# A hybrid block in float32: the first states on the other engines, two low parts moved, five sine batches, and the last biases ahead of the normalisation

## What was changed

- States: their sums go to banks T instead of O, so that the first `values` no longer waits for them. The first state (a product with a flag and the block mask) moves from VectorE to GpSimd, with masks made by ScalarE. The second state of a pair is no longer added up on GpSimd; TensorE adds its fresh part by one more product in `from_states`. The scores 4 to 7 go behind the output projection, and three groups of `keep_busy` shrink or go.
- Feed-forward: the low parts of two hidden groups go from VectorE to GpSimd, which reads a whole copy that ScalarE makes; weight parts are issued in another order, and the fourth low part of the down weights comes before those of the next weights.
- Attention B: the features of q's first group go ahead of the squares, at half the width; the second low part of the others' hidden units goes behind the first differences; four batches of sines become five (4, 4, 3, 3, 2 heads), and the last one's mixing products have half the width.
- Last feed-forward: its four bias products go ahead of the wait for the normalised input, in place of four `keep_busy` products.

```diff
-STATE_SUMS, STATE_FIRST = 6, 7
+STATE_SUMS = 6
...
+LAST_K = 6
 WARM_START, WARM_LAST = 2, 9
 
-K_HALVES = [(0, HKV // 2), (HKV // 2, HKV)]
+BATCHES = [(0, 0, 4), (0, 4, 8), (1, 0, 3), (1, 3, 6), (1, 6, 8)]
...
-    pool.wait_ge(s["state_aged"], 1)
-    pool.tensor_tensor(state[:, 1], state[:, 1], u_own, ALU.add).then_inc(s["states_made"], 1)
+    def first_state(sl, raw, flag):
+        pool.tensor_tensor(state[:, sl], raw, flagged[:, flag:flag + 1, :].broadcast_to([P, KT, P]), ALU.mult).then_inc(s["states_made"], 1)
+
+    pool.wait_ge(s["flagged"], 2)
+    pool.wait_ge(s["state_chain"], STATE_SUMS)
+    first_state(0, raw_oth[:], 1)
     pool.wait_ge(s["out_hi"], 1)
     pool.tensor_tensor(out_lo[:], out_f[:], low(out_hi[:]), ALU.subtract).then_inc(s["out_lo"], 1)
-    pool.wait_ge(s["state_aged"], 2)
-    pool.tensor_tensor(state[:, 2], state[:, 2], cst[:, C_BLOCK:C_BLOCK + P].unsqueeze(1).broadcast_to([P, KT, P]),
-                       ALU.mult).then_inc(s["states_made"], 1)
+    first_state(2, raw_own, 0)
...
-    pool.wait_ge(s["state_aged"], 3)
-    pool.tensor_tensor(state[:, 3], state[:, 3], u_oth, ALU.add).then_inc(s["states_made"], 1)
...
+    def hidden_low(i):
+        pool.wait_ge(s["h_hi0"], i + 1)
+        pool.wait_ge(s["h_whole"], i + 1)
+        _, ms, cols_ = hidden_group("0", i)
+        pool.tensor_tensor(h_lo_own[:, ms, :], h_whole[:, i, :].rearrange("p (m n) -> p m n", m=2), low(h_hi[:, ms, cols_]),
+                           ALU.subtract).then_inc(s["h_lo0p"], 1)
+
     up_low(3)
-    for i in range(3):
-        down_low(i)
+    down_low(0)
+    hidden_low(0)
+    down_low(1)
+    hidden_low(1)
+    down_low(2)
     pool.wait_ge(s["xn1o"], 1)
+    down_low(3)
     wb_low(0)
-    down_low(3)
     wb_low(1)
...
+    for flag in range(2):
+        act.activation(flagged[:, flag, :], cst[:, C_BLOCK:C_BLOCK + P], ACT.Copy, scale=cst[:, C_FIRST + flag:C_FIRST + flag + 1]).then_inc(s["flagged"], 1)
...
-    act.wait_ge(s["state_chain"], STATE_FIRST)
+    act.wait_ge(s["states_made"], 1)
     aged(1)
-    act.activation(state[:, 2], raw_own, ACT.Copy, scale=cst[:, C_FIRST:C_FIRST + 1]).then_inc(s["state_aged"], 1)
...
+    def hidden_whole(i):
+        ps, _, _ = hidden_group("0", i)
+        act.activation(h_whole[:, i, :], ps, ACT.Relu).then_inc(s["h_whole"], 1)
+
     hidden("0", 0)
     weights_high(3)
+    hidden_whole(0)
+    weights_high(4)
     hidden("0", 1)
-    weights_high(4)
     attended(2)
     attended(3)
     weights_high(5)
+    hidden_whole(1)
     hidden("0", 2)
...
-    for f in (1, 2, 0):
+    for f in (1, 0, 2):
...
-    hidden("0o", 1)
     act.wait_ge(s["norm_sq"], 1)
     act.activation(rs_y[:, 0:48], rs_t[:, 0:48], ACT.Ln).then_inc(s["norm_log"], 1)
     act.wait_ge(s["norm_log"], 1)
     act.activation(rs_y[:, 0:48], rs_y[:, 0:48], ACT.Exp, scale=-0.5).then_inc(s["norm_root"], 1)
+    hidden("0o", 1)
     load_table("trig_and_small")
...
-        return O[sl // 2][:, (sl % 2) * D:(sl % 2) * D + D].rearrange("p (g n) -> p g n", g=KT)
+        return T[sl // 2][:, (sl % 2) * D:(sl % 2) * D + D].rearrange("p (g n) -> p g n", g=KT)
...
-    st.wait(dve)
-    st.done(dve.scalar_tensor_tensor(out=state[:, 0], in0=raw_oth[:], scalar=cst[:, C_FIRST + 1:C_FIRST + 2], in1=blocks,
-                                     op0=ALU.mult, op1=ALU.mult))
-    assert st.n == STATE_FIRST
...
-    decayed(8)
     for t in range(2):
         residual(t)
         statistics("x1_ready", x1[t], t, t + 1)
-    inverse_std(2, range(2), lambda: decayed(9))
+    inverse_std(2, range(2), lambda: decayed(8))
     normalise("1", x1, range(2))
-    decayed(10)
-    decayed(11)
+    for i in range(9, 12):
+        decayed(i)
     split_lo("1", KT, slice(0, OWN), features(O[0]))
     part(3)
     dve.wait_ge(s["dn_in"], 16)
     part(4)
-    hidden_rest(dve, "0", 0)
     part(5)
     attended_low(2)
     attended_low(3)
-    hidden_rest(dve, "0", 1)
...
-    second_residual(0)
-    second_residual(1)
     for t in range(2):
+        second_residual(t)
         dve.wait_ge(s["sd_ready"], 5 + t)
...
-    hidden_low("0o")
-
     nm = Count(s["norm_chain"])
     h, y, u = rs_h[:], rs_y[:], rs_t[:]
     dve.wait_ge(s["squares_ready"], 1)
...
     phases(0)
-    differ(0, 0)
+    differ(0)
     phases(1)
-    differ(0, 1)
-    differ(1, 0)
-    differ(1, 1)
-    mixes(0, 0)
-    mixes_turned(0, 0)
-    mixes(0, 1)
-    mixes_turned(0, 1)
-    mixes(1, 0)
-    mixes_turned(1, 0)
-    mixes(1, 1)
-    mixes_turned(1, 1)
+    differ(1)
+    hidden_rest(dve, "0o", 1)
+    for i in range(2, len(BATCHES)):
+        differ(i)
+    for i in range(len(BATCHES)):
+        mixes(i)
+        mixes_turned(i)
...
-            pe.wait_ge(s["v_ready"], SLOTS)
+            pe.wait_ge(s["state_chain"], STATE_SUMS)
...
-        pe.wait_ge(s["v_ready"], sl + 1)
+        pe.wait_ge(s["v_ready"], 2 * (sl // 2) + 2)
         for g in range(KT):
             c0 = (sl % 2) * D + g * P
-            ins = pe.matmul(O[sl // 2][:, c0:c0 + P], k_dec[:, sl, g * P:(g + 1) * P], v_blocks(sl, g * HG, (g + 1) * HG),
+            ins = pe.matmul(T[sl // 2][:, c0:c0 + P], k_dec[:, sl, g * P:(g + 1) * P], v_blocks(sl, g * HG, (g + 1) * HG),
...
-        if i == 0:
-            pe.wait_ge(s["state_chain"], STATE_SUMS)
...
-        pe.wait_ge(s["states_made"], 1 if sls[0] < 2 else 3)
+        first, u = sls[0], u_own if sls[0] < 2 else u_oth
+        pe.wait_ge(s["state_aged"], 1 + first // 2)
         pe.wait_ge(s["q_dec"], 2)
-        for sl in sls:
-            ins = pe.matmul(pv_out(sl, g), state[:, sl, g, :], q_dec[:, g, QSLICE[sl]], start=False, stop=sl == sls[-1])
+        pe.matmul(pv_out(first, g), state[:, first, g, :], q_dec[:, g, QSLICE[first]], start=False, stop=False)
+        pe.matmul(pv_out(first + 1, g), u[:, g, :], q_dec[:, g, QSLICE[first + 1]], start=False, stop=False)
+        ins = pe.matmul(pv_out(first + 1, g), state[:, first + 1, g, :], q_dec[:, g, QSLICE[first + 1]], start=False, stop=True)
         ins.then_inc(s["o_ready"], 1)
 
     scores(2)
     scores(3)
-    keep_busy(T[0], 2)
...
-    for f in range(4, 8):
-        scores(f)
...
-    keep_busy(O[0], 2)
+    for f in range(4, 8):
+        scores(f)
     pe.wait_ge(s["x1_ready"], 2)
     part(3)
     values(8)
-    keep_busy(O[0], 4)
+    keep_busy(O[0], 2)
+    transposes("1", O[0], (0, 1), 0)
     values(9)
     from_states((2, 3), 0)
-    transposes("1", O[0], (0, 1), 0)
-    keep_busy(O[1], 2)
+    keep_busy(O[1], 1)
...
-        up_biases((0, 1))
+        if n_hi == "0":
+            up_biases((0, 1))
...
-        pe.wait_ge(s[f"h_lo{k}"], m // 2 + 1)
+        if k == "0" and m // 2 < BY_POOL:
+            pe.wait_ge(s["h_lo0p"], m // 2 + 1)
+        else:
+            pe.wait_ge(s[f"h_lo{k}"], m // 2 + 1 - (BY_POOL if k == "0" else 0))
...
     up_block("0", 2)
     part_product(4)
+    part_scale(5)
     up_block("0", 3)
+    part_product(5)
     values(10)
     values(11)
     from_states((2, 3), 1)
-    part(5)
     up_biases((2, 3))
     pe.wait_ge(s["up_lo"], 4)
     up_block("0", 4)
+    part(6)
     up_block("0", 5)
-    part(6)
+    part_scale(7)
     pe.wait_ge(s["o_lo"], 4)
     tok(A_OUT[2][:, 0:D], oT_hi, oT_lo, tile(2), out_hi, out_lo, 0, D).then_inc(s["attn_out"], 1)
+    part_product(7)
     up_block("0", 6)
-    part_scale(7)
     up_block("0", 7)
-    part_product(7)
 
     pe.wait_ge(s["x1_ready"], 3)
     for m in range(6):
         if m % 2 == 0:
             pe.wait_ge(s["dn_lo"], m // 2 + 1)
         down("0", 0, m)
-    for m in range(4):
+    for m in range(2):
         down("0", 1, m)
-    others_transposes()
     pe.wait_ge(s["dn_lo"], 4)
     for m in (6, 7):
         down("0", 0, m)
+    for m in range(2, 4):
+        down("0", 1, m)
+    others_transposes()
...
-        pe.wait_ge(s["q_sq"], f if f else 3)
+        pe.wait_ge(s["q_sq"], (2, 1, 3)[f])
...
-                out_ = FEATURES[t][:, :].rearrange("p (w n) -> p w n", w=2)[:, :, f * 64:(f + 1) * 64]
-                ins = pe.matmul(out_, term[:, f, t * P:(t + 1) * P], r[:].rearrange("p h e -> p (h e)").unsqueeze(1).broadcast_to([P, 2, 64]),
+                ins = pe.matmul(FEATURES[t][:, f * 64:(f + 1) * 64], term[:, f, t * P:(t + 1) * P], r[:].rearrange("p h e -> p (h e)"),
...
+    random_features(0)
     squares(1)
-    squares(2)
-    squares(0).then_inc(s["squares_ready"], 1)
-    random_features(0)
+    squares(0)
...
+        w = 1 if t == 1 and k >= LAST_K else 2
+        out_ = MIXED[r][:, 0:w * P].rearrange("p (w a t n) -> p t w a n", w=w, t=2, n=16)[:, t]
         turns_ = mix_turns[rows_, t, k * H * TURNS:(k + 1) * H * TURNS]
-        return pe.matmul(out_, v_places[rows_, t, k, :], turns_.unsqueeze(1).broadcast_to([32, 2, H * TURNS]),
+        return pe.matmul(out_, v_places[rows_, t, k, :], turns_.unsqueeze(1).broadcast_to([32, w, H * TURNS]),
                          start=t == 0 and k == 0, stop=t == 1 and k == HKV - 1)
 
-    for t in range(2):
```

(88 more changed lines are left out.)

## The program it belongs to

```python
x = x + attn_a(layernorm(x), ...)     # block-wise decayed linear attention, H=16, d=16, block 64
x = x + ffn(layernorm(x), ...)        # 4 bit weights + rank 16 part, hidden 1024
x = x + attn_b(layernorm(x), ...)     # random Fourier features, rotary q and k
x = x + ffn(layernorm(x), ...)
# attn_a, one block after another:
#   o  = ((q @ k.T) * intra_decay) @ v + (q * q_decay) @ S
#   S  = blk_decay * S + (k * k_decay).T @ v
# ffn: w = (q - 7.5) * repeat(scale, 64);  y = relu(x @ w_up + b_up + x @ a @ b);  out = y @ w_down + b_down + y @ a2 @ b2
# attn_b: n = |x|;  p = (x / max(n, 1e-6)) @ R.T;  feats = [sin p, cos p] / sqrt(F)
#   kv = einsum('bhsf,bhsd->bsfd', kp, v);  out = einsum('bhsf,bsfd->bhsd', qp, kv)
# x is (4, 512, 256) float32; attn_b works on sequences of 256 tokens
```

## Baseline

| what | value |
|---|---|
| time, median of 2 runs (range) | 99.53 us (99.3 to 99.76) |
| profiled execution, its own time | 99.87 us |
| its span, slowest core (all cores 96.5 to 97.8) | 97.8 us |
| granted TensorE clock, mean per core | 0.997 to 1.0 |
| TensorE busy, matrix products | 89.3 us, 91% |
| TensorE busy, weight loads | 78.2 us, 80% |
| VectorE / ScalarE / GpSimd busy | 68.6 / 50.4 / 40.9 us |
| chain that ended last, by engine | TensorE 40%, VectorE 14%, ScalarE 11%, DMA 10%, issue 10%, GpSimd 8% |

### Its profile

The page is one execution under the profiler, slowest core; times in us unless marked ns, Lnnn a source line. Parts: engine busy times, 40 slices in busy tenths (PEclk is TensorE's granted clock), DMA queues, the critical chain, the costliest instruction groups (busy, mean ns, idle before and its releaser), DMA issues.

```text
span 97.8 us, 2204 instructions; the slowest of 8 cores (96.5 to 97.8 us)
## 1 busy us (share of the span) xinstructions
PE 89.3 (91%) x872; PEld 78.2 (80%) x872; DVE 68.6 (70%) x167; ACT 50.4 (52%) x121; POOL 40.9 (42%) x41
## 2 busy tenths in 40 slices
PE   0998999999989999999997899999999997999980
PEld 0426879978757968999996887999989995999980
DVE  0398638998889798877999784796999367253300
ACT  5036949999952422164946054457699415324000
POOL 7000792997959765055559605800492000000000
DMA  1889999995002100000000011000000000000011
GB/s 18 262 188 294 310 339 296 311 350 203 8 0 62 55 0 0 7 0 0 0 0 7 0 27 27 0 0 0 10 0 0 7 0 0 0 0 0 7 54 54
DMA packets 3034, 7.08 MB, mean 72 GB/s; under 512 B 464, under 2 KB 1360, under 8 KB 2768
## 3 DMA queue, kind: packets, MB, share of 16 engines
q1 hardware_dynamic: 3024, 6.94, 23.3%
HBM read 6.54 MB, written 0.26 MB: 70 GB/s over the span
## 4 chain that ended last, share of the span: by engine, by line
PE 40%; DVE 14%; ACT 11%; DMA 10%; issue 10%; POOL 8%; SPq 3%; POOLq 1%; DVEq 0%
DMA attending<-lora 10%; PE quad L1491 4%; PE bank L1265 4%; ACT decay L536 4%; PE bank L1076 3%; PE bank L1060 3%; PE bank L1062 3%; PE bank L1061 3%; PE bank L1274 3%; PE quad L1228 2%; ACT q_alone L560 2%; DVE stats L880 2%; POOL decay L497 2%; DVE dn_f L808 2%; PE quad L1062 2%
## 5 line engine op out<-in xcount | busy, mean ns | idle before, releaser
L1060 PE MATMUL bank<-dn_hi,h_hi 128*128 128x256 f32 x40 | 11.5, 286 | 0.9 <-POOL dn_lo L461 0.9
L1062 PE MATMUL bank<-dn_lo,h_hi 128*128 128x256 f32 x40 | 11.1, 277 | 0.0
L1061 PE MATMUL bank<-dn_hi,h_lows 128*128 128x256 f32 x40 | 11.1, 277 | 0.0
L358 DVE SCALAR_TENSOR_TENSOR h_lows<-quad,h_hi 128x512 fp32r<-128x512 f32 x10 | 6.8, 686 | 4.0 <-ACT h_hi L617 4.0
L617 ACT ACTIVATE h_hi<-quad 128x512 fp32r<-128x512 f32 x10 | 5.9, 597 | 7.2 <-PE quad L1062 3.6
L408 POOL TENSOR_TENSOR qkv_lo<-qkv_f,qkv_hi 128x256 fp32r<-128x256 f32 x6 | 5.2, 895 | 9.6 <-ACT qkv_hi L524 7.8
L507 ACT ACTIVATE rs_t<-mv,eps 128x2 f32<-128x2 f32 (+1 forms) x7 | 2.1, 295 | 13.1 <-DVE mv L759 4.3
L1060 PEld LDWEIGHTS bank<-dn_hi,h_hi 128*128 128x128 f32 x40 | 7.5, 188 | 1.2 <-POOL dn_lo L461 1.1
L1076 PE MATMUL bank<-cst 128*128 128x128 f32 (+1 forms) x56 | 8.4, 284 | 0.0
L294 DVE TENSOR_TENSOR attending<-quad,decay 128x512 f32<-128x512 f32 x12 | 7.6, 684 | 0.7 <-PE quad L1228 0.4
L1076 PEld LDWEIGHTS bank<-cst 128*128 128x128 f32 x56 | 7.2, 192 | 0.6 <-issue 0.3
(11 more groups left out here) (217 smaller groups left out, 271.3 us busy)
## 6 DMA issues: line engine op xcount, KB each, us to landing
up_f<-up_q SPq DMA_DIRECT2D x1, 1024.0 KB, 11.7
dn_f<-dn_q SPq DMA_DIRECT2D x1, 1024.0 KB, 15.4
qkv_f<-wqkv SPq DMA_DIRECT2D x2, 384.0 KB, 6.5
attending<-lora SPq DMA_DIRECT2D x1, 768.0 KB, 9.7
xin<-x SPq DMA_DIRECT2D x2, 256.0 KB, 3.4
qkv_f<-wb SPq DMA_DIRECT2D x1, 512.0 KB, 6.9
row<-rows SPq DMA_DIRECT2D x1, 448.0 KB, 12.8
cst<-table SPq DMA_DIRECT2D x1, 320.0 KB, 7.4
```

What stands on the lines that cost most here:

```text
L358: dve.scalar_tensor_tensor(out=dst, in0=ps, scalar=0.0, in1=low(h_hi[:, ms, cols_]), op0=ALU.max, op1=ALU.subtract).then_inc(s[f"h_lo{k}"], 1)
L1060: pe.matmul(ps, a_hi, b_hi, start=start, stop=False)
L1061: pe.matmul(ps, a_lo, b_hi, start=False, stop=False)
L1062: return pe.matmul(ps, a_hi, b_lo, start=False, stop=stop)
```

## Timing with the edit

New time over old: 1.0314, so slower.

The changed kernel took 102.66 us (median of 11 runs, 102.32 to 103.3) against 99.66 us for the kernel before (median of 10, 99.23 to 100.06). The ratio is 1.0314, with a 95% interval from 1.0283 to 1.0344: 3.0 us slower, where 1.7 us faster was forecast. The profiled execution has a span of 100.7 us on its slowest core against 97.8, with the clock granted in full. Ratios, their intervals and the ranges of the experiments leave out one execution of the kernel before (102.27 us) and one of an experiment (108.94 us), in which cores had a lower granted clock, down to 0.84 in the second.

A forecast was written before the change was run, and what follows sets the result against it. TensorE, busy 91% of the span at a clock near 1.0, was taken as the bound. Gains of 0.3 + 0.9 + 0.3 + 0.5 = 2.0 us, cut to 1.7 for new waits, gave 97.8 us, range 96.4 to 99.4.

The forecast's parts named there:

- The low parts of two hidden groups moved off VectorE, 0.9 us won in the feed-forward: Feed-forward: VectorE sheds two 0.64 us low parts, so the last down-weight part comes well over 1 us earlier; 0.9 us won.
- The wait that was to vanish: Feed-forward: TensorE stands 0.89 us for the last low part of the down weights, made from 52.80 to 54.07.
- strongest way to the other side: VectorE's sums 1 us later, four longer `from_states` cost 0.9 us, GpSimd's down-weight parts no earlier; about 100.2 us.
- Attention A, 0.3 us won: Front: values skip state sums, VectorE loses 1.01 us first state, less filler, against 0.9 us of added products; 0.3 us won.
- The mixing, 0.3 us won: Mixing: 16 instructions instead of 32 behind the last turn, 0.5 us less, and part of that turn (0.42 us); 0.3 us won.
- the way against it: Mixing: a fifth batch and the low part put behind the differences load VectorE, which sets the pace there.
- The last biases, 0.5 us won: End: two bias products of 0.47 us leave the path, since TensorE waits for the normalisation anyhow; 0.5 us won.

## Afterwards

### Why the prediction was wrong

The kernel became 3.0 us slower (99.66 to 102.66 us, ratio 1.031), where 97.8 us was forecast. The main cause, for about half of the loss, is an order on VectorE. TensorE's transposes of the third tile were put behind the last down products of tile 0 and two of tile 1. VectorE's low part of that tile then waits 3.68 us, and the residual of the first tile, next in VectorE's program, waits with it. Since the change also makes each tile's residual and normalisation one after the other, the second tile's residual starts at 59.28 us (median over the cores) instead of 55.73, and attention B starts 3.0 us later, of which these two moves make about 1.5. With only the transposes put back the kernel took 101.33 us, with the residual order put back too 101.11 us, and the old kernel with only these two changes 101.28 us. With the residual order alone put back it took 102.06 us.

The Trainium skill states it in "PSUM — Partial Sum Buffer", section Engine vs sequencer instructions: "ScalarE/VectorE/GpSimdE queues are strict FIFO." The trace agrees: VectorE was idle for 3.68 us ahead of the low part while tile 0's down products ended, and began the residual only behind it, at 57.63 us.

Point by point:

- **The low parts of two hidden groups moved off VectorE, 0.9 us won in the feed-forward: this step failed.** It took VectorE's work ahead of the last low part of the down weights for what sets that part's time. But the part waits for the third tile's output product on TensorE, and then for its residual and normalisation, which stand ahead of it in VectorE's program. In the kernel before, TensorE began that product at 46.77 us and VectorE its residual at 48.21 us without a wait:

```profile
46.77 0.28 PE L1060 MATMUL bank<-out_hi,oT_hi 128*128 128x256 f32 x1
```

```profile
48.21 0.42 DVE L889 TENSOR_TENSOR xn<-bank,xbias 128x256 f32<-128x256 f32 x1
```

  In the changed kernel the product begins at 47.97 us, and VectorE, with less to do, is idle three times instead:

```profile
47.97 0.28 PE L1059 MATMUL bank<-out_hi,oT_hi 128*128 128x256 f32 x1
```

```profile
45.91 0.49 DVE L871 TENSOR_TENSOR oT_lo<-bank,oT_hi 128x128 fp32r<-128x128 f32 x2 [1.12 <-ACT oT_hi L617]
46.89 0.69 DVE L820 SCALAR_TENSOR_TENSOR dn_f<-dn_f,bank 128x512 f32<-128x512 int32 x1 [0.49 <-PE bank L1157]
...
48.88 0.42 DVE L897 TENSOR_TENSOR xn<-bank,xbias 128x256 f32<-128x256 f32 x1 [0.51 <-PE bank L1061]
```

  So in the kernel before VectorE's own work did hold that residual, by an estimated 0.5 us (1.44 us from the start of the product to the residual against 0.91 us in the changed kernel), and in the changed kernel TensorE does. With transposes and residuals put back the kernel took 101.11 us, and with these low parts on VectorE again besides, 100.97 us. The wait that was to vanish grew from 0.89 to 1.68 us: GpSimd begins the part 0.74 us later, at 53.54 us on the slowest core, and TensorE asks for it after eight down products instead of ten, at 53.2 us in both kernels and not earlier.
- **The residuals and the transposes had no term in the sum.** The diff showed both moves, and the prediction priced neither; its strongest way to the other side looked at the sines, the longer products and GpSimd. This omission is worth 1.5 us, as the runs show.
- **Attention A, 0.3 us won: wrong in sign.** The values, which no longer wait for the state sums, begin 0.4 us earlier, as read. But VectorE begins its next group of decayed scores no earlier without the 1.01 us first state; it is idle for 1.12 us instead. The rows of the kernel before and of the changed one:

```profile
27.61 2.48 DVE L294 TENSOR_TENSOR attending<-quad,decay 128x512 f32<-128x512 f32 x4 [0.31 <-PE bank L1265]
```

```profile
27.60 2.49 DVE L295 TENSOR_TENSOR attending<-quad,decay 128x512 f32<-128x512 f32 x4 [1.12 <-PE bank L1262]
```

  Each of the four outputs costs one product more, 0.22 us. The scores 4 to 7 only changed places with the output projection (before and after):

```profile
31.39 1.22 PE L1228 MATMUL quad<-q_alone,kT 32*128 32x128 f32 x32
```

```profile
33.96 1.22 PE L1227 MATMUL quad<-q_alone,kT 32*128 32x128 f32 x32
```

  The up products are reached later, 38.58 against 38.12 us (median over the cores). With all of attention A put back on top of transposes and residuals the kernel went from 101.11 to 100.6 us; the intervals of the two ratios overlap, but the down products start 0.54 us earlier and the last output 0.51 us.
- **The mixing, 0.3 us won: wrong in sign, but the way against it was named.** All times are medians over the cores. The low part of 0.69 us put among VectorE's differences moves the first sum of squares: it comes 4.74 us after VectorE starts on the phases, where it came 4.07 us after. Nothing was won where that low part stood before: from the query products to the phases it takes 6.86 us against 6.90. From the first sum to the last turn five batches take 4.29 us, where four took 3.89. The smaller last batch gave what was counted: from the last turn to the product behind the mixing it takes 1.74 us in place of 2.38. In all about 0.4 us is lost. The row of the low part, from VectorE's timeline in the changed kernel, the first sum, and the mixing's products behind it:

```profile
73.44 0.69 DVE L361 SCALAR_TENSOR_TENSOR h_lows<-quad,h_hi 128x512 fp32r<-128x512 f32 x1
...
75.30 0.69 DVE L1003 TENSOR_REDUCE bank<-v_pad 128x64 f32<-128x512 f32 x1
...
76.59 4.12 PE L1494 MATMUL quad<-attending,decay 32*128 32x128 f32 x128 [0.70 <-POOL decay L509]
```

- **The last biases, 0.5 us won: right.** From the first up product of the last feed-forward to the last output it takes 11.79 us instead of 12.42, 0.6 us less, and the input's normalisation still ends the wait ahead of it. The gain is that of the two bias products that stood between up products. The other two, which stood ahead of the first up product, had covered ScalarE's high part: TensorE now waits 0.47 us for it, in the last row below, and had no such wait before. The four bias products run inside the wait for the normalisation:

```profile
82.83 1.11 PE L1517 MATMUL quad<-sel_r,bias_r 128*128 128x512 f32 x4
...
83.78 1.28 PE L1075 MATMUL bank<-cst 128*128 128x128 f32 x10
...
85.53 0.66 PE L1524 MATMUL bank<-cst,xn 128*128 128x128 f32 x4 [0.47 <-DVE xn L757]
86.66 0.39 PE L1096 MATMUL quad<-xT_hi,up_hi 128*128 128x256 f32 x1 [0.47 <-ACT xT_hi L724]
```

With transposes, residuals and attention A all put back, the kernel is still 0.8% slower than before. The medians put that in the feed-forward (down products 0.45 us later, done 0.9 us later) and up to the first sum of the sines (0.6 us), less 0.2 us behind that sum and 0.6 us of the biases. Which of the reordered weight parts costs the first was not tried.

### What to carry to other kernels

When an instruction of one engine is moved to a later place, look up who consumes it and what stands behind that consumer in its own program: the cost is that of the first urgent instruction behind it, not that of the one that was moved. A loop that finishes one tile before it touches the next is harmless only while the first tile is early enough; held up once, it passes the whole delay on. And before work is taken off an engine to hasten a result, look up when the inputs of the instructions ahead of that result arrive, in the changed order: here VectorE had 1.3 us less to do, and its idle time of 1.12, 0.49 and 0.51 us took the place of that work.

### What the runs showed of the hardware

The random features' products were cut from 128 to 64 columns, and took no less time. The windows of their 24 instructions on TensorE, in the kernel before and in the changed one (stretch, its length, busy time of matrix products and of weight loads, granted clock):

```profile
64.60:67.30 2.70, 2.66 (x24) 2.70 (x24) 1.00 0.00 0
```

```profile
66.30:70.30 4.00, 2.78 (x24) 2.74 (x24) 1.00 0.00 0
```

That is 0.11 us for each at 128 columns and 0.12 us at 64; the second stretch is longer since the squares lie inside it. Each has a weight load of 128 columns of its own, which did not change. The Trainium skill, in "TensorE: Matmul & The Clock Gate", section LDWEIGHTS (loading the stationary operand), puts a weight load at its columns divided by 1.2, in ns; for 128 columns that is an estimate of 107 ns, and the trace agrees with 0.11 to 0.12 us for each product with its load. That the load is what sets this pace is not shown by a run of its own.
